# Half of the softmax division moved from GpSimd to VectorE in a two-layer chunked cross-attention

### Which function is being tuned?

```python
def _chunk_attn(q, k, v, masks, W_in, b_in, W_out, b_out):   # q = k = v = ctx
    ...
    scores = jnp.einsum('bnqhd,bnkhd->bnhqk', qh, kh) * scale
    km = masks[:, 0, :].reshape(N, nc, CHUNK)                # CHUNK = 64
    scores = scores + jnp.where(km[:, :, None, None, :] > 0, 0.0, NEG)
    attn = jax.nn.softmax(scores, axis=-1)
    out = jnp.einsum('bnhqk,bnkhd->bnqhd', attn, vh).reshape(N, T, C)
    out = out @ W_out.T + b_out
    return out.transpose(0, 2, 1) * masks
...
out = _chunk_attn(q, k, v, masks, W_in, b_in, W_out, b_out) + x
mu = jnp.mean(out, axis=2, keepdims=True)
var = jnp.mean(jnp.square(out - mu), axis=2, keepdims=True)
return (out - mu) * jax.lax.rsqrt(var + EPS)
```

### Which lines change?

The second half of each unit is multiplied by its inverse on VectorE, right behind its reciprocal. GpSimd multiplies the first half only. The one counter that told TensorE of divided halves becomes two.

```diff
@@ tensor, transposes
-                pe.wait_ge(divided, 2 * u + hf + 1)
+                pe.wait_ge((first_divided, second_divided)[hf], u + 1)
@@ vector
+            def divide(u, l):
+                dve.wait_ge(inverted, 2 * u + 2)
+                nc.vector.tensor_tensor(per_softmax(soft[l][:, 1]), per_softmax(soft[l][:, 1]),
+                                        inv_total[:, l, 1, :].unsqueeze(2).to_broadcast([P, SOFTMAXES, CHUNK]),
+                                        ALU.mult).then_inc(second_divided, 1)
@@ dve_block
                     sums(u, l, 1)
                     invert(u, l, 1)
+                    divide(u, l)
                     if l == 1 and before:
                         dve.wait_ge(x_added, r + 1)
                         statistics(0, r, b)
@@ last unit on vector
             for hf in range(HALVES):
                 sums(u, 1, hf)
                 invert(u, 1, hf)
+            divide(u, 1)
@@ gpsimd
-            def divide(u, l, hf):
-                pool.wait_ge(inverted, 2 * u + hf + 1)
-                nc.gpsimd.tensor_tensor(per_softmax(soft[l][:, hf]), per_softmax(soft[l][:, hf]),
-                                        inv_total[:, l, hf, :].unsqueeze(2).to_broadcast([P, SOFTMAXES, CHUNK]),
-                                        ALU.mult).then_inc(divided, 1)
+            def divide(u, l):
+                pool.wait_ge(inverted, 2 * u + 1)
+                nc.gpsimd.tensor_tensor(per_softmax(soft[l][:, 0]), per_softmax(soft[l][:, 0]),
+                                        inv_total[:, l, 0, :].unsqueeze(2).to_broadcast([P, SOFTMAXES, CHUNK]),
+                                        ALU.mult).then_inc(first_divided, 1)
@@ pool_block
                     for hf in range(HALVES):
                         shift(u, l, hf)
-                    for hf in range(HALVES):
-                        divide(u, l, hf)
+                    divide(u, l)
                     if l == 1 and norm0:
                         add_residual(i - 1 - LAG)
```

More of the change, by code:

```diff
@@ L156, in build_attention @@
         masked, topped, totalled, inverted = sem("masked"), sem("topped"), sem("totalled"), sem("inverted")
+        second_divided = sem("second_divided")
         o_lo_stored, w_taken = sem("o_lo_stored"), sem("w_taken")
@@ L162, in build_attention @@
         last_res1_added, last_norm1_done = sem("last_res1_added"), sem("last_norm1_done")
-        shifted, divided, x_added, res1_added = sem("shifted"), sem("divided"), sem("x_added"), sem("res1_added")
+        shifted, first_divided, x_added, res1_added = sem("shifted"), sem("first_divided"), sem("x_added"), sem("res1_added")
         ctx_lo_ready, rstd_ready, norm_ready = sem("ctx_lo_ready"), sem("rstd_ready"), sem("norm_ready")
```

### What did one profiled run look like?

How to read it: one execution, slowest core, us unless ns; L and a number is a source line. 1 busy time by engine, 2 the same in 40 slices (tenths; PEclk the granted TensorE clock), 3 DMA queues, 4 the chain that set the end, 5 groups by cost and what they waited for, 6 DMA issues and landing times.

```text
span 2067.0 us, 103914 instructions
## 1 busy us (share of the span) xinstructions
PE 2009.6 (97%) x44544; PEld 1729.7 (84%) x44544; DVE 1563.5 (76%) x1997; ACT 1371.7 (66%) x1855; POOL 1443.3 (70%) x745
## 2 busy tenths in 40 slices
PE   6899999999999999999999999999999999999994
PEld 5788888888888888888888888888888888888883
DVE  4667777877777877777777777777778778777776
ACT  4556666666676676676676676666666666766765
POOL 4566677676677677677676776776767776776764
PEclk9999999999999999999999999999999999999997
DMA  3233333333333343342343333333333333323423
GB/s 115 66 94 91 81 94 107 96 114 97 105 114 92 106 119 87 107 124 86 105 121 91 104 117 96 104 112 91 114 105 97 114 96 106 115 89 109 120 75 128
DMA packets 246424, 212.21 MB, mean 103 GB/s; under 512 B 48768, under 2 KB 180352, under 8 KB 246400
## 3 DMA queue, kind: packets, MB, share of 16 engines
q1 hardware_dynamic: 246400, 211.88, 35.2%
HBM read 111.16 MB, written 33.55 MB: 70 GB/s over the span
## 4 chain that ended last, share of the span: by engine, by line
PE 88%; POOL 3%; DVE 3%; issue 3%; ACT 1%; DMA 0%; POOLq 0%; DVEq 0%; ACTq 0%; SPq 0%
PE scores L286 32%; PE proj L286 32%; PE scores L350 9%; PE att L391 8%; PE att L369 4%; PE proj L369 3%; POOL res L839 1%; POOL soft L822 1%; DVE total L643 1%; POOL soft L816 1%; ACT soft L488 1%; DVE stats L669 0%; DVE o_lo L618 0%; POOL rstd L848 0%; ACT res L505 0%
## 5 line engine op out<-in xcount | busy, mean ns | idle before, releaser
L816 POOL TENSOR_TENSOR soft<-soft,top 128x1024 f32<-128x1024 f32 x256 | 488.2, 1907 | 410.5 <-DVE top L639 410.5
L822 POOL TENSOR_TENSOR soft<-soft,inv_total 128x1024 f32<-128x1024 f32 x256 | 488.4, 1908 | 130.0 <-DVE inv_total L647 129.9
L631 DVE TENSOR_TENSOR soft<-scores,key_neg 128x1024 f32<-128x1024 f32 x256 | 312.3, 1220 | 190.6 <-PE scores L350 153.7
L643 DVE TENSOR_REDUCE total<-soft 128x16 f32<-128x1024 f32 x256 | 312.3, 1220 | 66.2 <-ACT soft L488 58.9
L286 PE MATMUL proj<-ctx_hi,w_in_lo 128*128 128x512 f32 x1024 | 336.8, 410 | 10.7 <-DVE w_in_lo L728 10.7
L484 ACT ACTIVATE softT<-att 128x1024 f32<-128x1024 f32 x128 | 131.2, 1025 | 295.6 <-PE att L369 295.6
L286 PE MATMUL proj<-ctx_lo,w_in_hi 128*128 128x512 f32 x1024 | 322.5, 396 | 1.5 <-issue 1.5
L286 PE MATMUL proj<-ctx_hi,w_in_hi 128*128 128x512 f32 x1024 | 322.8, 396 | 0.0
L639 DVE TENSOR_REDUCE top<-soft 128x16 f32<-128x1024 f32 x256 | 312.4, 1220 | 8.8
L488 ACT ACTIVATE soft<-soft 128x1024 f32<-128x1024 f32 x256 | 270.6, 1057 | 51.6 <-POOL soft L816 49.2
L499 ACT ACTIVATE o_hi<-att,bias_in 128x512 fp32r<-128x512 f32 x254 | 161.0, 685 | 211.8 <-PE att L391 211.8
(11 more groups left out here) (56 smaller groups left out, 3441.4 us busy)
## 6 DMA issues: line engine op xcount, KB each, us to landing
v<-v_new SPq DMA_DIRECT2D x512, 128.0 KB, 2.5
ctx_raw<-ctx_dram SPq DMA_DIRECT2D x64, 512.0 KB, 5.4
mask<-mask_dram SPq DMA_DIRECT2D x128, 256.0 KB, 3.4
x_raw<-x_dram SPq DMA_DIRECT2D x64, 512.0 KB, 4.0
out_dram<-res SPq DMA_DIRECT2D x64, 512.0 KB, 2.7
key_mask<-mask_dram SPq DMA_DIRECT2D x128, 64.0 KB, 2.7
res<-w_in_t_dram SPq DMA_DIRECT2D x2, 768.0 KB, 5.8
res<-w_out_t_dram SPq DMA_DIRECT2D x2, 256.0 KB, 4.8
```

The costliest lines, as they stand in the source:

```text
L631: nc.vector.tensor_tensor(soft[l][:, hf].rearrange("p r c g k -> p r (c g k)"), scores[:, :, hf * cols:(hf + 1) * cols], key_neg[:, hf].re ...
L643: nc.vector.reduce_sum(total[:, l, hf, :], per_softmax(soft[l][:, hf]), AX.X).then_inc(totalled, 1)
L816: nc.gpsimd.tensor_tensor(per_softmax(soft[l][:, hf]), per_softmax(soft[l][:, hf]), top[:, l, hf, :].unsqueeze(2).to_broadcast([P, SOFTMAX ...
L822: nc.gpsimd.tensor_tensor(per_softmax(soft[l][:, hf]), per_softmax(soft[l][:, hf]), inv_total[:, l, hf, :].unsqueeze(2).to_broadcast([P, S ...
```

### What were the times without the change?

| | |
|---|---|
| time, median of 3 | 2069.11 us (2068.19 to 2069.13) |
| profiled execution: its time / its span | 2069.09 us / 2067.0 us |
| granted TensorE clock, mean | 0.991 |
| busy: PE / DVE / ACT / POOL | 97% / 76% / 66% / 70% of the span |
| L822, POOL, the division, 128x1024 | 256 x 1908 ns = 488.4 us |
| L631, DVE, 128x1024 with one operand in PSUM | 256 x 1220 ns |
| wait of TensorE's transposes for POOL's L822 | 6.1 us in 16 waits |

### Faster or slower?

New time over old: 1.0656, so slower.

The changed kernel takes 2207.38 us (median; 2195.01 to 2212.89) against 2069.08 us, a ratio of 1.0656 with a 95% interval of 1.0626 to 1.0685: slower by 6.6%. The profiled execution took 2207.43 us, with a span of 2205.6 us against 2067.0.

A forecast was written before the change was run, and what follows sets the result against it. The prediction took TensorE, busy for 97% of the span, to bound the kernel. About 109 us lost in 59 odd units, less 3 to 6 us of waits given back, led to 2174 us, range 2105 to 2192.

The forecast's parts named there:

- the direction: Whole kernel: slower, with a chance of 0.88, against 0.05 for faster and 0.07 for the same.
- the collision: Odd units: GpSimd's residual addition starts just before VectorE's division, which waits for its end; scores start 1.85 us late.
- What bounds the kernel: Whole kernel: TensorE is busy for 97% of the span and in the middle hardly waits.
- The alternative, that the two slow each other: Odd units: the division takes 1.87 us, the loss is about 0.75 us a unit, the time near 2113 us.
- The waits given back: TensorE's 16 waits for GpSimd's division cost 6.1 us in all; 3 to 6 us of that come back.
- The 59 odd units with a residual lose about 109 us: Odd units with a residual: scores start 1.85 us late in each, about 109 us in all.
- The other side: Odd units: VectorE comes first, GpSimd waits, the division is hidden; about 2065 us, with 0.05 chance for faster.

### Why the prediction had the direction and the collision right, and the time too low

The forecast was 2174 us with an upper bound of 2192; the measured 2207.38 us lies above it.

*What bounds the kernel.* It said that TensorE sets the time and has no room for lateness of its inputs. That holds: between 200 and 2000 us of the kernel before TensorE was busy for 1796.6 of 1800 us, and of the 97.4 us for which its scores wait in the changed kernel, 92.2 came out as more idle time. With 46.4 us more of busy time they make up the 138.6 us by which the span grew.

*The collision.* It said that GpSimd's residual addition, freed from the second division, starts just ahead of VectorE's division in 59 odd units, and that VectorE then waits for its end and finishes 1.06 us behind it. This is the main cause of the loss, and it was shown: the late divisions make TensorE's scores wait 97.4 us of the 138.6, and most of the rest is the clock behind these waits. In the changed kernel the addition starts 0.32 us first, the division takes 3.16 us instead of 1.23, and it ends 1.08 us behind the addition. With a single added wait that holds the addition back until the division is over, the kernel took 2064.09 us. With the division replaced by an equally long sum over one tensor, beside the same addition, it took 2063.55 us. VectorE's masking of the scores, with one of its two operands in PSUM, takes its usual 1.22 us beside a GpSimd addition, so it is the reading of two operands from SBUF that made the division wait. The alternative, that the two slow each other (2113 us), does not fit, since the addition kept its 2.40 us beside the division. The Trainium skill, in "SBUF — State Buffer", section "Who interferes with whom", says of two operations that contend: "Issue order, not op shape, decides who blocks." The trace agrees: 3.16 us for VectorE when it came second, 2.95 instead of 2.39 us for GpSimd when it did. The same section has an operation of VectorE with one SBUF input run free beside GpSimd, which the 1.22 us of the sum bears out.

*The waits given back.* TensorE's transposes had waited 6.1 us for the second division on GpSimd, and the forecast let 3 to 6 us of that come back. In the changed kernel they wait 1.9 us for the one on VectorE, so about 4 came back.

*The step that failed.* "The 59 odd units with a residual lose about 109 us" counted only how late the scores start: 1.85 us in each unit. The pause itself was sized nearly right, at 97.4 / 58 = 1.68 us in the trace (no scores follow the last of the 59). But the sum has no term for TensorE's speed behind a pause, as if it went on at full clock, and often it does not: behind 40 of the 58 pauses the granted clock falls to its lower level (1.2 GHz), and the 260 products that follow take 5.00 us, where they take 4.00 behind a pause without a fall. At about 1.0 us each these falls are some 41 of the 46.4 us of busy time that the sum lacks. With six dead products in each pause but the last, the clock stayed at 1.00, TensorE's own work took 2007.3 us, as before the change (2009.6), and the kernel took 2175.40 us while the collision remained. Over the 59 units the loss averages 138.6 / 59 = 2.35 us. The Trainium skill, in "TensorE: Matmul & The Clock Gate", section "What's actually happening", says of this clock that "the default state is throttled, and activity releases the throttle"; the clock in these rows, 0.66 behind an empty pause and 1.00 behind a filled one, agrees, though 18 of the empty pauses were followed by no fall.

*The other side.* Its way to a faster kernel was that VectorE comes first, with about 2065 us. The changed kernel does not run in that order, but the one with the added wait does, and its 2064.09 us is 0.9969 (0.9957 to 0.9982) of the time of the kernel before, which took 2070.04 us beside it. The order of two starts 0.3 us apart turned a gain of 0.3% into a loss of 6.6%.

### What carries over to other kernels?

Before work moves from GpSimd to VectorE, look at what GpSimd will start in the freed time: an addition of 2.4 us that moved up cost a division of two SBUF tensors 1.9 us, and one wait that fixed their order undid it. Where TensorE is the bound, price a new pause by its length and by the clock behind it; here pauses of 1.68 us came to an average loss of 2.35 us per unit. A pause filled with dead products lost only its length here, but a fill where there was no pause cost its own time.

### What did the hardware show that was not expected?

Pauses of TensorE of 1.65 to 1.69 us were enough for the granted clock to fall behind them, in 40 of 58 cases (one of these 1.82 us long), at about 1.0 us each; in the other 18, of 1.65 to 1.69 us too, it stayed at 1.00. What decides between them was not tried. The executions of the changed kernel also spread from 2195.01 to 2212.89 us, with mean clocks between 0.956 and 0.966, the faster ones at the higher clock.
